# Fewer parked chunks, an earlier start of the destination pass, and loops written out in a graph kernel

## The edit

17 chunks (0, 2, ..., 32) are parked in place of 25. Five of them are gathered in the second mean pass (three ahead of it, one each at chunks 20 and 36), eight in the third (six ahead of it, two within it) and four behind it. Every other chunk (32 of 49) is gathered in the destination pass. The ring slots of the destination pass are shifted by one. The first mean-product loads (PL, five chunks) and parked loads of the destination pass are issued inside the third mean pass. On TensorE and VectorE the lookups of the destination pass stand behind the chain's stages, two or three chunks ahead, where they were nine or ten chunks ahead in front of them. All loops that were hardware loops of eight chunks are written out chunk by chunk. Some semaphores are merged.

```diff
-            after = {-1: 3, U - 1: 3} | {k: 1 for k in range(13, NC, 6)}
-            order, at = {}, first
-            for k in sorted(after):
-                order[k] = [parking(i) for i in range(at, at + after[k])]
-                at += after[k]
+            order, at = {}, {"mean1": 0, "mean2": 5, "dst": 13}[phase]
+            for k, n in {"mean1": ((-1, 3), (20, 1), (36, 1)), "mean2": ((-1, 6), (20, 1), (36, 1)), "dst": ((-1, 4),)}[phase]:
+                order[k] = [parking(i) for i in range(at, at + n)]
+                at += n
             return order
...
+        def in_ring(c):
+
+            return At("dstx", 0, c.index() + 1, per=NC + 1)
...
-            unrolled("dst", [(11, low_load), (6, parked_load), (4, pl_load)], NC)
+            def early(f, ahead, chunks):
+
+                return lambda c: f(At("dst", 0, c.index() - ahead)) if 0 <= c.index() - ahead < chunks else None
...
+            unrolled("mean2", [(6, flag_load), (DENSE + 8, second(x_load)), (6, parks_stored("mean2")), (1, prod_store), (DENSE, second(x_store)),
+                               (0, early(pl_load, 40, 5)), (0, early(parked_load, 41, U))], NC)
+            added.end(sp, "dense")
+            unrolled("dst", [(5, parks_stored("dst")), (5, low_load), (6, later(parked_load, U)), (4, later(pl_load, 5))], NC)
...
-            park_gather(parking(NPARK - 1))
+            for one in parks_behind("dst")[-1]:
+                park_gather(one)
 
             def dst_gather(c):
-                if c.index() % 2 == 0:
+                if c.index() in PARKED:
                     return
...
-            run(pe, "dst", [(9, look_up), (4, chain_t), (3, chain_1), (2, chain_2), (1, chain_y)], NC)
+            unrolled("dst", [(4, chain_t), (3, chain_1), (2, chain_2), (1, chain_y), (2, look_up)], NC)
...
-            run(dve, "dst", [(10, look_hot_rows), (9, look_take), (1, add_gathered), (0, norm)], NC)
+            unrolled("dst", [(1, add_gathered), (3, look_hot_rows), (2, look_take), (0, norm)], NC)
...
-            run(dve, "attend", [(1, att_max), (0, edge_measure), (AHEAD, node_measure(0)), (0, edge_norm),
+            unrolled("attend", [(1, att_max), (0, edge_measure), (AHEAD, node_measure(0)), (0, edge_norm),
```

More of the change, by code:

```diff
@@ L81, in _had @@
                 break
-            had += -(-(chunks - slot) // self.n)
+            had += self._count(chunks, slot, None)
             if name == phase:
@@ L85, in _had, with _count @@
         return had
+    def _count(self, chunks, slot, upto):
+        if isinstance(chunks, list):
+            return len([i for i in chunks if i % self.n == slot and (upto is None or i <= upto)])
+        return -(-(chunks - slot) // self.n)
     def of(self, c):
@@ L92, in after @@
         assert ago % self.n == 0
+        for name, chunks in self.phases:
+            if name == c.phase and isinstance(chunks, list):
+                slot = c.slot(self.n)
+                return (self._had(c.phase, slot, False) + self._count(chunks, slot, c.index()) - ago // self.n + self.credit) * self.by
         return (c.use(self.n) + (self._had(c.phase, c.slot(self.n), False) + 1 - ago // self.n + self.credit)) * self.by
@@ L108, in end, with unrolled @@
             eng.wait_ge(self.sems[slot], (self._had(phase, slot, True) + self.credit) * self.by)
-def run(eng, phase, stages, count, to_end=True, middle=None):
+def unrolled(phase, stages, count, middle=None):
     stages = [(*one, count)[:3] for one in stages]
-    whole = min(chunks - 1 - lead for lead, _, chunks in stages) // U
-    def single(s):
+    for s in range(-max(lead for lead, _, _ in stages), count):
+        if s == 0 and middle:
+            middle()
         for lead, f, chunks in stages:
             if 0 <= s + lead < chunks:
[L121 to L140, removed]
+                f(At(phase, (s + lead) // U, (s + lead) % U, s + lead == chunks - 1))
 def take(ap, start, n):
@@ L177, in gnn_kernel @@
     attended = dram("attended", (EP, D))
-    parked = dram("x_at_dst", (-(-NC // 2), P, TPC * D))
+    parked = dram("x_at_dst", (17, P, TPC * D))
     prod_table = [dram(f"mean_product{i}", (EP + ZEROS, D)) for i in range(3)]
@@ L327, in gnn_kernel @@
         CONST = 10
+        LOADED = 16 * (len(W_FILES) + H + 3)
         go = sem("go")
@@ L339, in gnn_kernel @@
         turned = sem("turned")
-        keys_out, near_in, rows_out = sem("keys_out"), sem("near_in"), sem("rows_out")
+        keys_moved, rows_out = sem("keys_moved"), sem("rows_out")
         keys_made, flags_made = sem("keys_made"), sem("flags_made")
@@ L371, in gnn_kernel @@
         MEANS = [(f"mean{i}", NC) for i in range(3)]
-        NPARK = -(-NC // 2)
+        NPARK = 17
+        PARKED = [2 * i for i in range(NPARK)]
+        DIRECT = [("dstx", [i + 1 for i in range(NC) if i not in PARKED])]
         PARK = [("park", NPARK)]
@@ L378, in gnn_kernel @@
         ATT2, ATT3 = [("attend", 2 * NC)], [("attend", 3 * NC)]
-        gathered = signal("gathered", U, 64, MEANS + ATT, 0)
-        dst_in = signal("dst_in", 4, 64, [("dst", NC - NPARK)], 0)
+        gathered = signal("gathered", U, 64, MEANS + DIRECT + ATT, 0)
         m_turned = signal("m_turned", 2, 1, MEANS)
@@ L388, in gnn_kernel @@
         x_in = signal("x_in", U, 16, NODES + REST)
-        pl_in = park_out = signal("pl_in_or_park_out", U, 48, PARK + DST)
+        pl_in = signal("pl_in", U, 48, DST)
+        park_out = signal("park_out", 2, 16, PARK)
         t_done, t_kept = signal("t_done", 2, 1, CHAIN), signal("t_kept", 2, 1, CHAIN)
@@ L399, in gnn_kernel @@
         n_done = signal("n_done", 2, 1, CHAIN)
-        x_out = parked_in = signal("x_out_or_parked_in", 4, 16, [("dense", NN), ("dst", NPARK), ("attend", NN)])
+        x_out = signal("x_out", 4, 16, NODES)
+        parked_in = signal("parked_in", 4, 16, PARK)
         e_done, e_out = signal("e_done", 1, 1, ATT), signal("e_out", 2, 16, ATT)
@@ L519, in _ @@
             for h in range(H):
-                sp.dma_start(wexp_rows[HD * h:HD * (h + 1), :], Wexp[h:h + 1, :].to_broadcast([HD, H])).then_inc(small_loaded, 16)
+                sp.dma_start(wexp_rows[HD * h:HD * (h + 1), :], Wexp[h:h + 1, :].to_broadcast([HD, H])).then_inc(w_loaded, 16)
             for i, b in enumerate((bl0, bl1)):
-                sp.dma_start(bcol[:, i:i + 1], b.rearrange("(p a) -> p a", a=1)).then_inc(small_loaded, 16)
-            sp.dma_start(b2[:, :], bl2.rearrange("(a n) -> a n", a=1).to_broadcast([P, D])).then_inc(small_loaded, 16)
+                sp.dma_start(bcol[:, i:i + 1], b.rearrange("(p a) -> p a", a=1)).then_inc(w_loaded, 16)
+            sp.dma_start(b2[:, :], bl2.rearrange("(a n) -> a n", a=1).to_broadcast([P, D])).then_inc(w_loaded, 16)
             for i in range(2):
@@ L534, in _ @@
             for w in range(2):
-                sp.dma_start(key_row[w][1:SORT + 1].rearrange("(p f) -> p f", f=LINE), keyf[:, w, :]).then_inc(keys_out, 16)
-            sp.wait_ge(keys_out, 32)
+                sp.dma_start(key_row[w][1:SORT + 1].rearrange("(p f) -> p f", f=LINE), keyf[:, w, :]).then_inc(keys_moved, 16)
+            sp.wait_ge(keys_moved, 32)
             sp.wait_ge(zero_out, 16 * (4 + 2 * ZEROS // P))
@@ L539, in _ @@
                 for side in range(2):
-                    sp.dma_start(near[:, w, side, :], key_row[w][2 * side:2 * side + SORT].rearrange("(p f) -> p f", f=LINE)).then_inc(near_in, 16)
+                    sp.dma_start(near[:, w, side, :], key_row[w][2 * side:2 * side + SORT].rearrange("(p f) -> p f", f=LINE)).then_inc(keys_moved, 16)
             sp.wait_ge(low_made, 1)
@@ L582, in park_store @@
                 hold(sp, "sp")
-                sp.dma_start(parked[one.index()], park[:, one.slot(PARKS), :, :].rearrange("p t d -> p (t d)")).then_inc(park_out.of(one), 48)
+                sp.wait_ge(park_out.of(one), park_out.free(one))
+                sp.dma_start(parked[one.index()], park[:, one.slot(PARKS), :, :].rearrange("p t d -> p (t d)")).then_inc(park_out.of(one), 16)
             def parks_stored(phase):
@@ L597, in _ @@
             unrolled("mean1", [(6, flag_load), (DENSE + 8, first(x_load)), (6, parks_stored("mean1")), (1, prod_store), (DENSE, first(x_store))], NC)
[L598 to L601, removed]
             def pl_load(c):
[L604 to L607, removed]
+                if c.index() < U:
+                    read = At("mean2", 0, 3 * c.index() + 3)
+                    sp.wait_ge(m_seg.of(read), m_seg.after(read))
+                    sp.wait_ge(m_stored.of(c), m_stored.after(At("mean2", 0, c.index())))
+                    hold(sp, "sp")
+                else:
+                    if c.index() == U:
+                        m_stored.end(sp, "mean2")
+                    sp.wait_ge(u2_done.of(c), u2_done.after(c, U))
+                    hold(sp, "sp")
+                    sp.wait_ge(added.of(c), added.after(c, U))
+                    hold(sp, "sp")
                 for i in range(3):
@@ L611, in parked_load @@
```

(79 more changed lines are left out.)

8 lines of the change are left out of this document (3 added, 5 removed).

## What the kernel has to compute

```python
def _sage_conv(x, src, dst, Wl, bl, Wr):
    msg = x[src]
    summed = jax.ops.segment_sum(msg, dst, num_segments=N_NODES)
    cnt = jax.ops.segment_sum(jnp.ones((src.shape[0],), x.dtype), dst, num_segments=N_NODES)
    mean = summed / jnp.maximum(cnt, 1.0)[:, None]
    return mean @ Wl.T + bl + x @ Wr.T
...
    # first layer: three _sage_conv, relu after the first and the second
    x = _layernorm(x + _L0_gnn_ref(...), axis=-1)
...
    # second layer: attention over the edges, softmax by src, subtracted from the node values
    out_e = attn[:, :, None] * (v + ev)
    agg = jax.ops.segment_sum(out_e, src, num_segments=n)
    out = (v_nodes - agg).reshape(n, EH * HD) @ W_out
...
    x = _layernorm(x + _L1_gnn_ref(...), axis=-1)
```

## Where the time went without the edit

| what | before |
|---|---|
| time, median of 3 runs (lowest to highest) | 2542.1 us (2539.62 to 2543.8) |
| profiled execution, its own time / its span | 2539.86 us / 2538.1 us |
| PE, DVE, ACT, POOL busy, share of the span | 69%, 68%, 45%, 69% |
| mean granted TensorE clock | 0.853 |
| POOL's share of the chain that ended last | 38% |
| "issue" in the chain that ended last | 19% |

### Profiler output for the unedited kernel

One profiled execution on the slowest core, in us unless ns is written; L12 is line 12 of the kernel. 1 busy time (PEld: TensorE's weight loads), 2 busy tenths in 40 slices (PEclk: granted clock), 3 DMA queues, 4 the chain that ended last, 5 costly groups with the idle time before them and its releaser, 6 DMA issues.

```text
span 2538.1 us, 40507 instructions
## 1 busy us (share of the span) xinstructions
PE 1743.3 (69%) x9906; PEld 1246.3 (49%) x9906; DVE 1716.6 (68%) x5656; ACT 1139.1 (45%) x2655; POOL 1755.0 (69%) x1778
## 2 busy tenths in 40 slices
PE   4655666998878988867778756888878877860000
PEld 2325665666645665546656545555555555540000
DVE  7777887787757777756676644989888878870000
ACT  7961111555535555313333325767666666640000
POOL 0037777777777777717777777777777777766776
PEclk7558999999989999878899877999999999985555
DMA  0016766776767576565666624454555545433221
GB/s 23 1 49 151 168 163 164 211 213 178 220 179 206 169 225 194 158 159 147 168 175 167 190 85 135 154 156 152 148 150 156 143 145 152 141 95 114 90 90 51
DMA packets 374366, 370.40 MB, mean 146 GB/s; under 512 B 47379, under 2 KB 289950, under 8 KB 374210
## 3 DMA queue, kind: packets, MB, share of 16 engines
q1 hardware_dynamic: 317762, 259.71, 34.8%
q0 software_dynamic: 56448, 109.10, 16.8%
HBM read 239.45 MB, written 135.79 MB: 148 GB/s over the span
## 4 chain that ended last, share of the span: by engine, by line
POOL 38%; issue 19%; DVE 19%; PE 12%; DMA 5%; ACT 5%; DVEq 1%; SPq 0%; POOLq 0%; ACTq 0%
POOL GX L698 20%; POOL hsrc L698 6%; POOL out_dram L765 6%; POOL park L720 3%; PE bank L948 2%; DMA GX<-in_x_dram,col_i 2%; DVE stats L1372 2%; ACT normed L1042 2%; ACT normed L1043 2%; PE bank L874 2%; POOL x_prime L765 2%; PE bank L795 2%; PE bank L878 1%; DVE hsrc L1523 1%; PE bank L919 1%
## 5 line engine op out<-in xcount | busy, mean ns | idle before, releaser
L698 POOL DMA_INDIRECT GX<-mean_product,lookup x392 | 414.8, 1058 | 119.5 <-issue 118.6
L698 POOL DMA_INDIRECT GX<-in_x_dram,col_i x196 | 186.2, 950 | 210.6 <-issue 209.4
L874 PE MATMUL bank<-h,wt 128*128 128x512 f32 x588 | 308.9, 636 | 1.0 <-ACT h L1056 0.7
L1072 ACT ACTIVATE logv<-mv,eps 128x4 f32<-128x4 f32 x245 | 72.2, 295 | 486.5 <-DVE mv L1377 486.4
L765 POOL DMA_INDIRECT x_prime<-normed,col_i x196 | 197.0, 1005 | 118.9 <-DVE normed L1388 65.9
L765 POOL DMA_INDIRECT out_dram<-XN,col_i x196 | 193.1, 985 | 75.8 <-issue 49.0
L698 POOL DMA_INDIRECT GX<-in_edge_attr_dram,col_i x196 | 187.6, 957 | 61.7 <-issue 59.3
L698 POOL DMA_INDIRECT hsrc<-x_prime,lookup x196 | 188.9, 964 | 59.7 <-issue 59.7
L698 POOL DMA_INDIRECT hsrc<-x_prime,col_i x196 | 185.6, 947 | 59.7 <-issue 59.7
L1410 DVE TENSOR_TENSOR_SCAN seg<-flag,seg,hsrc 128x512 f32<-128x512 bf16 x98 | 126.4, 1290 | 120.2 <-ACT hsrc L1087 116.5
L894 PEld LDWEIGHTS bank<-wt,h 128*128 128x128 f32 x1176 | 151.8, 193 | 49.9 <-issue 48.0
(11 more groups left out here) (219 smaller groups left out, 4621.9 us busy)
## 6 DMA issues: line engine op xcount, KB each, us to landing
mean_product<-prod SPq DMA_DIRECT2D x147, 256.0 KB
hsrc<-mean_product SPq DMA_DIRECT2D x147, 256.0 KB, 4.9
XN<-in_x_dram SPq DMA_DIRECT2D x98, 256.0 KB
x_prime<-normed SPq DMA_DIRECT2D x98, 256.0 KB, 3.3
XN<-x_prime SPq DMA_DIRECT2D x98, 256.0 KB
out_dram<-normed SPq DMA_DIRECT2D x98, 256.0 KB, 2.5
flag<-same_dst_row SPq DMA_DIRECT2D x147, 128.0 KB, 4.5
XN<-low_row SPq DMA_DIRECT2D x98, 128.0 KB
```

Source lines behind the costliest of these rows:

```text
L698: pool.indirect_dma_start(buf[:, c.slot(U), t, :], None, table, bass.IndirectOffsetOnAxis(ap=cols[:, at:at + 1], axis=0)).then_inc(sig.of( ...
L874: last = pe.matmul(psum[:, :], wt[:, T_R[i], :], before[:, c.slot(2), :], start=True, stop=not dst_phase)
```

## Timing with the edit

The kernel now needs 12.4% more time.

The changed kernel takes 2857.24 us (median of 4 runs, 2856.91 to 2857.57) where the kernel before takes 2540.86 us (4 runs, 2539.29 to 2543.8): ratio 1.1244, 95% interval 1.1224 to 1.1263. It is 316 us slower, all runs alike.

What follows compares the result with a forecast made beforehand. The prediction took GpSimd's one-by-one issue of gathers and scatters as the bound from the first mean pass on. Gains of 23 and 17 us less 15 made 25 us, giving 2516 us, between 2494 and 2532 in 8 of 10 cases.

Steps and rivals of the forecast that it cites:

- The time is set by GpSimd's issues; nothing that another engine does can matter much: From the first mean pass on, GpSimd issues every gather and scatter in turn, one every 1.24 to 1.36 us.
- The 47.7 us wait of the prologue goes: GpSimd's single wait for the first normed rows, behind the prologue's lookups, should go with lookups behind the chain and earlier loads.
- The mean passes give 23 and 17 us, and not more, because TensorE becomes the limit: Second and third mean passes lose 38 and 27 us of issues; TensorE's busy 277.8 and 275.0 us limit the gains.
- The moved gathers cost the destination pass 15 us: Destination pass: 340 issues at about 1.3 us, 440 us, plus some 20 of waits and tail: 460 against about 445.
- Loops written out are worth almost nothing: VectorE's 12.1 us idle without a releaser, read as loop turns, lies in the attention stretch, where GpSimd is saturated.
- The way to the slower side: Eight issues for each of the destination pass's last 15 chunks, TensorE-bound mean passes at lower clock: idle outweighs 47.7 us, about 2550 us.

## Looking back

### Why the prediction was wrong

The forecast was 2516 us, 25 us faster; the kernel took 2857.24 us, 316 us slower than before. The main cause is a ring through SyncE's program order in the destination pass. The load of the lookup row waits for VectorE's compare of three chunks ahead, which since the change is made in the same step and behind that step's sum; the loads of the mean products stand behind that wait; TensorE needs them in the next step and idles until they have landed, 341.0 us in 43 waits (under 6 us with the ring opened). A chunk takes 15.2 us in place of 7.7. With those loads put ahead of the waiting one and nothing else edited the kernel took 2558.5 us; with them issued five chunks ahead in place of four, 2554.5 us. The kernel before with the lookups moved behind the chain took 2561.9 us, and 2859.8 us once the lookup row's load had one more chunk of lead, which closes the ring there.

Step by step:

- *The time is set by GpSimd's issues; nothing that another engine does can matter much.* This held for the mean passes of both kernels, and it is the step that failed in the destination pass. From it I summed GpSimd's issues of the destination pass to 460 us and never asked whether the new leads leave the others able to keep that pace. The pass took 790.2 us from the last mean gather to the first attention gather (450.1 before), with GpSimd 41% busy and waiting 360.6 us for normed rows. SyncE, which has no row of busy time, was the engine whose order decided; the numbers needed were in the diff and the kernel (leads of the row's load and of the compare 11 and 10 before, 5 and 3 after, a wait two chunks back).
- *The 47.7 us wait of the prologue goes.* Right in the main: the wait for the first normed rows shrank to 19.7 us, and the first sum comes at 1085.7 us where it came at 1127.0.
- *The mean passes give 23 and 17 us, and not more, because TensorE becomes the limit.* The sum came out at 31 us (647.5 to 616.5 us from the first gather of the second pass to the last of the third), and for another reason. From first to last gather the two passes fell by 36.1 and 35.0 us, the whole of the issues taken out, and GpSimd never stood waiting for TensorE there, though TensorE was busy for 285.5 of 315 us. The border between the passes took 40.1 us back: 12 more issues, and 25.4 us in which GpSimd waited for a park buffer (there are four, and six chunks are now gathered ahead of the third pass), whose store stands in SyncE's order behind a load that waits for VectorE. The passes gave 71 us and not 40, the border took 40 for which the forecast had no term; that the two leave 31 is luck. The count was off by one as well: four parked chunks left the third pass and not five, as the last of the 25 was gathered behind it.
- *The moved gathers cost the destination pass 15 us.* Mis-sized, even without the ring. With the mean-product loads five chunks ahead the stretch from the last mean gather to the first attention gather took 493.2 us, 43 more than before. About 18 of those are the lookups' place behind the chain, which the forecast priced at nothing: put back in front, the kernel went from 2558.5 to 2540.3 us. There the stretch still took 472.9 us, 23 more than before. TensorE waited for gathered rows 96.7 us from 1030 to 1530 us, against 59.2 in the kernel before, which fits gathers that were taken out of the mean passes and now arrive late; no run changed that alone.
- *Loops written out are worth almost nothing.* Nearly: alone they took the kernel from 2541.0 to 2535.0 us (ratio 0.9979, interval 0.9967 to 0.9991). In its profiled execution, the fastest of ten, 6.5 us of the gain lay in the second and third mean pass and 3.7 in the destination pass, and 0.6 us from the first attention gather on, where the forecast had seen the only idle time of loop turns.
- *The way to the slower side* was named as new idle time from eight issues a chunk and a lower clock, 2550 us. That is near what the change takes once the ring is opened (2554.5 and 2558.5 us), but by luck: 18 us of that are the lookups' place, and the clock of the mean passes was not lower (0.97 from 425 to 740 us, 0.95 from 762 to 1042; before 0.96 and 0.92). It was not the loss either: the ring was missing among the ways, and with it 300 us.

The lower clock does belong to the loss, as a follower. From 1100 to 1800 us the granted clock is 0.71, and TensorE needs 359.8 us for 1738 matmuls; in the kernel before, from 1139 to 1500 us at 0.90, it needed 283.5 us for 1734. That is 76 us more busy time for the same work, after waits of some 8 us a chunk (341.0 us in 43). With the ring opened by loads five chunks ahead the clock in the pass was 0.87 (1100 to 1500 us) and 1726 matmuls took 293.0 us, so the clock fell because of the ring. The windows of the kernel before and of the one with the ring opened (length, busy us and instructions of TensorE, its weight load, VectorE, ScalarE and GpSimd, then the clock):

```profile
1139.00:1500.00 361.00, 283.45 (x1734) 220.09 (x1734) 247.43 (x1026) 124.26 (x269) 266.69 (x267) 0.90 0.61 160
```

```profile
1100.00:1500.00 400.00, 293.04 (x1726) 224.21 (x1727) 248.05 (x1031) 122.57 (x257) 288.58 (x290) 0.87 0.54 147
```

Left open: what the wait for the park buffers costs the kernel, as every variant of the changed kernel that was run has it. And the ring was closed both times with the lookups behind the chain. Whether the new leads close one of that length with the lookups in front and the waiting load first was not tried.

### What to carry to other kernels

When a lead or the place of a stage changes, check each in-order queue for a wait that stands in front of a load: subtract the buffers from the loader's lead and compare with the lead of the engine that frees them; a step of slack that goes from one to none can put the landing time of a load behind that wait into each iteration. The same look finds the store of a park buffer behind a load that waits for VectorE, 25.4 us. A busy engine sets the time only as long as the others can run ahead of it, so an expectation that sums its issues needs a look at the slack of the rest, the engine that only issues loads above all. Work moved out of a stage in which one engine is saturated paid its full price there (35 to 36 us a pass), and was spent again at the border of the passes and where it landed.

### What was not expected of the hardware

One chunk more of lead turned 2561.9 into 2859.8 us without any engine having more work to do. In the destination pass of the changed kernel, which is 340 us longer, TensorE needed 76 us more for nearly the same matmuls, 59 of them in one group (L893, L878 before: 161.5 us for 704 against 102.3 for 712) that stands in the ring. In the turn from 1304 us (granted clock 0.56 from 1304 to 1311) eight matmuls of this group took 2.08 us as the first after the wait and 1.71 us a few us later; in the turn from 1338 us the later eight took 0.89 us (granted clock 0.85 from 1340 to 1343). This loop, which waits 8 us in each turn of some 15, stays at a mean granted clock of 0.71, between the two levels of 1.2 and 2.4 GHz, for 700 us.
